# Seven of the 32 expert pairs' down products in three fp32r products each, and the silu written to SBUF

**Profile.** One profiled execution on the slowest core, in us unless ns is written; L12 is line 12 of the kernel. 1 busy time (PEld: TensorE's weight loads), 2 busy tenths in 40 slices (PEclk: granted clock), 3 DMA queues, 4 the chain that ended last, 5 costly groups with the idle time before them and its releaser, 6 DMA issues.

```text
span 578.8 us, 8146 instructions
## 1 busy us (share of the span) xinstructions
PE 565.6 (98%) x2370; PEld 388.2 (67%) x2370; DVE 383.0 (66%) x937; ACT 304.3 (53%) x619; POOL 242.8 (42%) x313
## 2 busy tenths in 40 slices
PE   6979999999999999999999999999999999999996
PEld 6747676667666775667756667667766667566763
DVE  4978576774867658656676766677486774865543
ACT  3963374834557354752648337492465734475332
POOL 4337515263172531645424651526417263172540
PEclk9989999999999999999999999999999999999999
DMA  7464325432255421554234532443325532155320
GB/s 258 161 203 147 127 74 172 165 134 102 78 187 193 151 76 69 190 188 161 73 112 146 191 128 74 157 157 137 123 74 191 182 120 99 49 195 202 137 82 18
DMA packets 28891, 79.34 MB, mean 137 GB/s; under 512 B 3120, under 2 KB 9648, under 8 KB 28592
## 3 DMA queue, kind: packets, MB, share of 16 engines
q1 hardware_dynamic: 28128, 78.53, 39.4%
q10 hardware_dynamic: 720, 0.30, 0.2%
HBM read 75.67 MB, written 3.15 MB: 136 GB/s over the span
## 4 chain that ended last, share of the span: by engine, by line
PE 94%; DMA 2%; ACT 2%; DVE 1%; issue 1%; POOL 0%; SPq 0%; PEldq 0%; DVEq 0%; ACTq 0%; POOLq 0%
PE bank L1195 38%; PE bank L1030 12%; PE bank L1032 12%; PE bank L1031 12%; PE bank L1138 5%; PE bank L1122 2%; PE bank L1142 2%; PE bank L1147 2%; PE bank L1092 1%; PE bank L1106 1%; PE bank L1114 1%; PE bank L1101 1%; PE bank L1093 1%; DMA cwb<-cw_rows 1%; DMA cw_rows<-cws 1%
## 5 line engine op out<-in xcount | busy, mean ns | idle before, releaser
L1195 PE MATMUL bank<-prod,dn 128*128 128x512 f32 x512 | 248.4, 595 | 0.0
L968 DVE TENSOR_TENSOR prod<-bank,cwb 128x512 f32<-128x512 f32 x256 | 171.7, 682 | 89.6 <-ACT bank L689 81.9
L689 ACT ACTIVATE bank<-bank 128x512 f32<-128x512 f32 x264 | 146.7, 580 | 50.1 <-PE bank L1032 48.7
L1030 PE MATMUL bank<-xl,up_hi 128*128 128x512 f32 x264 | 147.7, 560 | 3.7 <-DVE prod L968 3.4
L1195 PEld LDWEIGHTS bank<-prod,dn 128*128 128x128 f32 x512 | 96.0, 190 | 56.7 <-issue 41.8
L1032 PE MATMUL bank<-xh,up_hi 128*128 128x512 f32 x264 | 104.2, 395 | 0.0
L1031 PE MATMUL bank<-xh,up_lo 128*128 128x512 f32 x264 | 103.7, 393 | 0.0
L517 POOL TENSOR_TENSOR mix<-decay,smask 128x512 f32<-128x512 f32 x32 | 41.9, 1310 | 132.2 <-DVE smask L898 132.1
L506 POOL TENSOR_TENSOR spread_hi<-upper,da_hi 128x512 fp32r<-128x512 f32 x32 | 34.7, 1085 | 94.5 <-DVE da_lo L817 94.5
L1030 PEld LDWEIGHTS bank<-xl,up_hi 128*128 128x128 f32 x264 | 50.0, 189 | 30.7 <-issue 19.0
L1031 PEld LDWEIGHTS bank<-xh,up_lo 128*128 128x128 f32 x264 | 50.1, 190 | 23.5 <-issue 20.4
(11 more groups left out here) (140 smaller groups left out, 748.5 us busy)
## 6 DMA issues: line engine op xcount, KB each, us to landing
cwb<-cw_rows SPq DMA_DIRECT2D x127, 512.0 KB, 4.2
x_tok<-x SPq DMA_DIRECT2D x8, 256.0 KB, 2.8
dn<-w_down SPq DMA_DIRECT2D x2, 1024.0 KB, 12.0
x_res<-x_t SPq DMA_DIRECT2D x8, 256.0 KB, 2.6
out<-S SPq DMA_DIRECT2D x8, 256.0 KB, 4.4
landing<-w_up SPq DMA_DIRECT2D x3, 512.0 KB, 9.2
cw_rows<-cws SPq DMA_DIRECT2D x16, 64.0 KB, 2.1
prod<-w_up SPq DMA_DIRECT2D x1, 512.0 KB, 7.3
```

What stands on the lines that cost most here:

```text
L689: act.activation(hid[:, :], hid[:, :], ACT.Silu).then_inc(u_read.sem, 1)
L968: dve.tensor_tensor(prod[:, p % DEPTH, :], u_bank(b, p)[:, :], cwb[:, i % BLOCKS, k % 2, :], ALU.mult)\
L1030: pe.matmul(out_, lhs_hi, rhs_lo, start=start, stop=False)
L1195: pe.matmul(bank[Y_BANK][:, :], dn[:, k, :], prod[:, p % DEPTH, :], start=False, stop=(p == NP))\
```

**Starting point.**

| | before |
|---|---|
| median of three runs | 581.11 us (580.78 to 582.49) |
| profiled execution | 580.77 us |
| its span | 578.8 us |
| PE (TensorE) busy | 565.6 us, 98% |
| DVE (VectorE) busy | 383.0 us, 66% |
| ACT (ScalarE) busy | 304.3 us, 53% |
| POOL (GpSimd) busy | 242.8 us, 42% |

**Task.**

```python
# x: (8, 512, 128); D=128, E=64 experts, F=64, TOP_K=8
xn = _layernorm(x)
s = _L0_attn_ref(xn, ...)                  # input projections, convolution, chunked scan, W_out
shared = silu(xf @ Ws_up) @ Ws_down        # xf = xn in rows of 128
aff = xf @ centroids.T
_, idx = top_k(aff + expert_biases, 8)
w = sigmoid(take_along_axis(aff, idx))
w = w / (sum(w) + 1e-08)
cw = zeros((T, E)).at[arange(T)[:, None], idx].add(w)
h = silu(einsum('td,edf->etf', xf, W_up))  # every expert for every token
y = einsum('etf,efd->etd', h, W_down)
routed = einsum('etd,te->td', y, cw)
x = x + s * silu(shared + routed)
```

**Change tried.** Seven pairs (18, 20, 21, 26 to 29) get their down product as three fp32r products, as the up products are. ScalarE copies the weighted tile to an fp32r high part (`ph`) two steps behind, and VectorE (18, 20, 21) or GpSimd (26 to 29) subtracts it for the low part (`pl`) three steps behind. The down weights of these pairs are landed in a tile of their own during the first sequence and split by GpSimd. The silu goes to four tiles `hid` in SBUF instead of back to PSUM, so an up product waits for the silu of four pairs before rather than for the weighting. The residual lands in the tile of the pick matrices, and GpSimd's decay of the state is issued at another place.

```diff
+HIDS = 4
+DEPTH, PARTS = 7, 4
+LOW_BY_VECTOR = [18, 20, 21]
+LOW_BY_POOL = [26, 27, 28, 29]
+SPLIT = sorted(LOW_BY_VECTOR + LOW_BY_POOL)
...
+        def make_low(eng, b, p, done):
+            k = SPLIT.index(p)
+            high_ready.wait(eng, b, k)
+            after_parts_use(eng, b, k)
+            eng.tensor_tensor(pl[:, k % PARTS, :], prod[:, p % DEPTH, :], ph[:, k % PARTS, :].bitcast(F32),
+                              ALU.subtract).then_inc(done.sem, 1)
...
             def load_residual(b):
+                if first(b):
+                    sp.wait_ge(s_spread_by_pe, BY_PE)
+                sp.dma_start(x_res, x_t[bass.ds(b, 1), :, :].rearrange("a d t -> (a d) t")).then_inc(xres_landed, 16)
...
+            def land_down_of_split():
+                sp.wait_ge(s_split_lo, 2 + 2)
+                sp.dma_start(land_split.rearrange("p a t -> p (a t)"), w_down[:, (NP - NS) * D:]).then_inc(s_down[2], 16)
...
             # GpSimd, step p
+                    if p - 3 in LOW_BY_POOL:
+                        make_low(pool, b, p - 3, low_by_pool)
                     mixer.advance(p)
...
             Mixer(enter(0)).advance(LAST)
+            pool.wait_ge(s_down[2], 16)
+            pool.tensor_scalar(dn_hi[:, :, :], land_split, 1.0, None, ALU.mult).then_inc(s_down_parts, 1)
+            pool.wait_ge(s_down_parts, 1)
+            pool.tensor_tensor(dn_lo[:, :, :], land_split, dn_hi[:, :, :].bitcast(F32), ALU.subtract)\
+                .then_inc(s_down_parts, 1)
...
             def activate(b, p):
                 u_filled.wait(act, b, p)
-                hid = u_bank(b, p)
-                act.activation(hid[:, :], hid[:, :], ACT.Silu).then_inc(u_read.sem, 1)
+                after_weighted(act, b, p)
+                act.activation(hid[:, p % HIDS, :], u_bank(b, p)[:, :], ACT.Silu).then_inc(u_read.sem, 1)
...
+            def high(b, p):
+                k = SPLIT.index(p)
+                prod_ready.wait(act, b, p)
+                after_parts_use(act, b, k)
+                act.activation(ph[:, k % PARTS, :], prod[:, p % DEPTH, :], ACT.Copy).then_inc(high_ready.sem, 1)
...
             # ScalarE, step p
+                    if p - 2 in SPLIT:
+                        high(b, p - 2)
...
-                dve.tensor_tensor(prod[:, p % DEPTH, :], u_bank(b, p)[:, :], cwb[:, i % BLOCKS, k % 2, :], ALU.mult)\
+                dve.tensor_tensor(prod[:, p % DEPTH, :], hid[:, p % HIDS, :], cwb[:, i % BLOCKS, k % 2, :], ALU.mult)\
                     .then_inc(prod_ready.sem, 1)
...
             # VectorE, step p
+                    if p - 3 in LOW_BY_VECTOR:
+                        make_low(dve, b, p - 3, low_by_vector)
...
             # TensorE, up
-                after(prod_ready, pe, b, p - len(U_BANK)) if p >= len(U_BANK) else \
-                    prod_ready.wait_previous(pe, b, p - len(U_BANK) + NQ)
+                after(u_read, pe, b, p - len(U_BANK)) if p >= len(U_BANK) else \
+                    u_read.wait_previous(pe, b, p - len(U_BANK) + NQ)
...
             # TensorE, down
+                if p in SPLIT:
+                    k = SPLIT.index(p)
+                    wait_low(pe, b, p)
+                    if b == 0 and k == 0:
+                        pe.wait_ge(s_down_parts, 2)
+                    mm3(bank[Y_BANK][:, :], dn_hi[:, k, :], dn_lo[:, k, :], ph[:, k % PARTS, :], pl[:, k % PARTS, :],
+                        start=False, stop=False).then_inc(down_done.sem, 1)
+                    return
```

More of the change, by code:

```diff
@@ L25 @@
 RING = 3
-DEPTH = 7
+HIDS = 4
[3 more added lines that the diff above has]
+SPLIT = sorted(LOW_BY_VECTOR + LOW_BY_POOL)
 BLOCKS = 4
@@ L93, in build @@
         up_hi, up_lo = sb("up_hi", [P, NP + 1, P], F32R), sb("up_lo", [P, NP + 1, P], F32R)
-        dn = sb("dn", [P, NP, D])
+        NS = len(SPLIT)
+        ORDER = [p for p in range(1, NP + 1) if p not in SPLIT] + SPLIT
+        dn = sb("dn", [P, NP - NS, D])
+        dn_hi, dn_lo = sb("dn_hi", [P, NS, D], F32R), sb("dn_lo", [P, NS, D], F32R)
         ws_land = sb("ws_land", [P, D])
@@ L147, in build @@
         prod = sb("prod", [P, DEPTH, T])
+        hid = sb("hid", [P, HIDS, T])
+        ph, pl = sb("ph", [P, PARTS, T], F32R), sb("pl", [P, PARTS, T], F32R)
         shared = sb("shared", [P, T], F32R)
@@ L151, in build @@
         landing = sb("landing", [P, 3, NP // 4 * P])
-        x_res = sb("x_res", [P, T])
+        x_res = pick[:, :, :, :].rearrange("p a j t -> p (a j t)")
+        land_split = landing[:, 0, 0:NS * D].rearrange("p (a d) -> p a d", d=D)
         bank = [ctx.enter_context(nc.psum_tensor(f"bank{i}", [P, 512], F32)) for i in range(8)]
@@ L239, in build @@
         s_piece = [sem(f"up_weights_{i}_landed") for i in range(4)]
-        s_down = [sem(f"down_weights_{i}_landed") for i in range(2)]
+        s_down = [sem(f"down_weights_{i}_landed") for i in range(3)]
         s_const = sem("constants_made")
@@ L243, in build @@
         s_setup = sem("setup_made")
+        s_down_parts = sem("down_weight_parts_made")
         s_pick = sem("pick_matrices_made")
@@ L284, in build @@
         prod_ready = signal("weighted_hidden_ready", NQ)
+        high_ready = signal("high_part_ready", NS)
+        low_by_vector = signal("low_part_by_vector_ready", max(1, len(LOW_BY_VECTOR)))
+        low_by_pool = signal("low_part_by_pool_ready", max(1, len(LOW_BY_POOL)))
         shared_high_ready = signal("shared_high_part_ready", 1)
@@ L345, in after_use, with wait_low, after_parts_use, after_weighted @@
         def after_use(eng, b, p):
-            if p >= DEPTH:
-                down_done.wait(eng, b, p - DEPTH)
-            else:
-                down_done.wait_previous(eng, b, max(q for q in range(NQ) if (q - p) % DEPTH == 0))
+            q = p - DEPTH if p >= DEPTH else max(q for q in range(1, NQ) if (q - p) % DEPTH == 0)
+            b = b if p >= DEPTH else b - 1
+            if q in SPLIT:
+                wait_low(eng, b, q)
+            else:
+                down_done.wait(eng, b, q)
+        def wait_low(eng, b, p):
+            if p in LOW_BY_POOL:
+                low_by_pool.wait(eng, b, LOW_BY_POOL.index(p))
+            else:
+                low_by_vector.wait(eng, b, LOW_BY_VECTOR.index(p))
+        def after_parts_use(eng, b, k):
+            if k >= PARTS:
+                down_done.wait(eng, b, SPLIT[k - PARTS])
+            else:
+                down_done.wait_previous(eng, b, SPLIT[max(m for m in range(NS) if (m - k) % PARTS == 0)])
+        def make_low(eng, b, p, done):
[4 more added lines that the diff above has]
+                              ALU.subtract).then_inc(done.sem, 1)
+        def after_weighted(eng, b, p):
+            if p >= HIDS:
+                prod_ready.wait(eng, b, p - HIDS)
+            else:
+                prod_ready.wait_previous(eng, b, max(q for q in range(NQ) if (q - p) % HIDS == 0))
         def first(b):
@@ L407, in load_residual @@
             def load_residual(b):
-                sp.dma_start(x_res[:, :], x_t[bass.ds(b, 1), :, :].rearrange("a d t -> (a d) t")).then_inc(xres_landed, 16)
+                if first(b):
+                    sp.wait_ge(s_spread_by_pe, BY_PE)
+                sp.dma_start(x_res, x_t[bass.ds(b, 1), :, :].rearrange("a d t -> (a d) t")).then_inc(xres_landed, 16)
             def store_weights(b):
@@ L433, in window @@
                 spread_weights(b, range(BLOCKS, BLOCKS + 2))
+                if first(b):
+                    land_down_of_split()
                 if done is not None:
@@ L448, in land_down @@
             def land_down(i):
-                sp.dma_start(dn[:, i * HALF:(i + 1) * HALF, :].rearrange("p a t -> p (a t)"),
-                             w_down[:, i * HALF * D:(i + 1) * HALF * D]).then_inc(s_down[i], 16)
+                end = min((i + 1) * HALF, NP - NS)
+                sp.dma_start(dn[:, i * HALF:end, :].rearrange("p a t -> p (a t)"),
+                             w_down[:, i * HALF * D:end * D]).then_inc(s_down[i], 16)
+            def land_down_of_split():
+                sp.wait_ge(s_split_lo, 2 + 2)
+                sp.dma_start(land_split.rearrange("p a t -> p (a t)"), w_down[:, (NP - NS) * D:]).then_inc(s_down[2], 16)
             for n, (src, hi, lo) in enumerate(SPLITS):
@@ L467, in _ @@
             for s in (var_ready, rstd_ready, xw_ready, mix_ready, yg_ready, rs_ready, stated_ready,
-                      spread_ready):
+                      spread_ready, low_by_pool):
                 s.start(pool)
@@ L523, in chunk_inputs, with decay_state @@
                                        decay[:, j, :, P - 1:P].to_broadcast([P, H, HP]), ALU.mult).then_inc(xw_ready.sem, 1)
+                def decay_state(j):
+                    grown_ready.wait(pool, b)
+                    state_ready.wait(pool, b, j - 1)
+                    pool.tensor_tensor(state_d[:, j - 1, :].rearrange("p (h n) -> p h n", h=H),
+                                       state[0:N, j - 1, :].rearrange("p (h n) -> p h n", h=H),
```

(25 more changed lines are left out.)

**Forecast.** The prediction took TensorE's own work to bound the kernel: 581.1 less 9.0 us for the split pairs, less 1 for the up product's wait, plus 1.5 for the first sequence, gives 572.6 us, range 569.5 to 577.

**After the run.** Slower: a run takes 12.7% more time than it did.

The changed kernel took 656.06 us, median of four runs (652.59 to 656.86), against 581.66 us for the kernel before (580.78 to 582.49): a ratio of 1.1266 (95% interval 1.1227 to 1.1306), 12.7% slower.

The account below looks back on a forecast made before the run.

Parts of the forecast that it names:

- What bounds the kernel: Whole kernel: TensorE sets the time, so shortening its own work shortens the kernel, as long as operands come in time.
- The price of the swap: Down products on TensorE: 0.86 us in f32 against about 0.70 for three fp32r; 56 split pairs save 9.0 us together.
- Three or four steps from weighting to down product: Step schedule: pairs 20, 21 and 26 to 29 have three or four steps from weighting to their down product.
- The pair it did warn of, 18: Pair 18 has only two steps, its subtraction standing behind pair 21's weighting, so a short wait may appear there.
- The allowance of 0.5 us per sequence, half of it to show: TensorE's possible short wait at pair 18: at most 0.5 us per sequence, half of it expected not to show.
- Fits in the idle time: Added copies and subtractions per sequence, ScalarE 4 us, VectorE 2, GpSimd 5 in some 70 us, fit in idle time.
- the wait that it takes away: The up product's wait for the weighting goes; it cost 3.4 us before, of which 1 us is counted as gain.
- The strongest way to slower: ScalarE waits for VectorE's weighting; TensorE waits 1.5 us per sequence at pairs 26-29 and 18; 584 us; slower: 0.05.
- The first sequence: GpSimd waits for and splits late down weights, some 5 us before its first mix; may cost 1 to 2 us.

**Why the prediction was wrong.**

It forecast 572.6 us, 9 us faster; the kernel took 656.1 us, 74 us slower. Two causes were shown. Of one split pair (21) VectorE makes the low part, the subtraction's result, too late for TensorE, which then stands still and runs on at half its clock. And with the silu in SBUF the weighting has both its inputs there, so that VectorE and GpSimd hold each other up.

- The split without the silu's move took 623.6 us, 43 us over the kernel before.
- The silu's move without the split took 595.3 us, 15 us over it.
- Together they cost 74 us, 17 more than the sum. The waits for low parts hardly grew (TensorE waited 19.8 us for VectorE's, where the split alone has 19.4). Those for VectorE's copy of `cum` and for its routing did: 15.4 and 11.5 us, against 3.1 and none with the silu moved alone, and none of either with the split alone. Extra GpSimd work added to the kernel with the silu alone in SBUF made the same two waits 10.7 and 15.6 us. The split adds GpSimd work too, 32 subtractions; that these make the 17 us was not tried by itself.

**What bounds the kernel.** The prediction took TensorE as the bound and argued that shorter TensorE work makes a shorter kernel as long as operands come in time. The first half was right. The condition failed.

**The price of the swap: right.** An f32 down product takes 0.86 us and three fp32r products start 0.23 us apart (378.96, 379.19 and 379.42 us for pair 20, with the silu in PSUM). 56 pairs at 0.16 us are 9 us of TensorE work; they were saved, and lost many times over in waits.

**"Three or four steps from weighting to down product": the step that cost most.** Steps were counted from the pair's own weighting. But pair 21's subtraction stands at VectorE's step 24, behind the weighting of pair 24, and its down product at TensorE's step 24: it had no slack. VectorE was busy without a break between pair 20's subtraction (377.87 us, in one sequence of the split with the silu in PSUM) and pair 21's (381.37), with scan, routing and the weighting of pair 24. The silu of pair 24, behind two table loads of 1.28 us on ScalarE, was ready some 0.14 us before that weighting began and did not hold it. So TensorE stood still for 2.4 us in seven of the eight sequences, then ran at half its clock (granted 0.50), and VectorE waited 2.97 us for TensorE's next projection. With pair 21 left whole, the split without the silu's move took 595.5 instead of 623.6 us. In the two profiles TensorE's waits for VectorE's low parts fell from 19.4 to 2.7 us. From the mean clocks, 0.977 of 621.8 us and 0.996 of 593.5 us, about 29 and 5 us were run at half clock, which costs half of that: 12 us less. The two make 28.6 us, and less the 1.3 us that the whole product costs again 27.3; the spans differ by 28.3. The pair it did warn of, 18, cost 0.4 us per sequence.

**The allowance of 0.5 us per sequence, half of it to show.** It was mis-sized, and it did not even stand in the sum: the 1.5 us there are those of the first sequence, and half of 0.5 us in eight sequences would have been 2 us more. In one sequence of the split with the silu in PSUM, TensorE waited 2.8 us for low parts of VectorE, 0.9 for weightings, 0.5 for ScalarE's `decay` and 0.4 for GpSimd's low parts: 4.6 us, and the low clock comes on top. The sequences lay 75.05 us apart there and 68.98 before.

**"Fits in the idle time".** Busy shares were added up (4 us for ScalarE, 2 for VectorE, 5 for GpSimd per sequence). The added work does fit. But the engines take their instructions in order, and what counts is where a new instruction stands: with VectorE's subtraction ahead of a weighting instead of behind it, same work, the time fell from 623.6 to 603.2 us.

**The silu's move: its price was missing.** The prediction counted only the wait that it takes away, 1 us of 3.4. That wait stayed, 3.1 us long, in front of the down product, so 0.3 us at most were gained. The prediction did not ask from where VectorE then reads. A weighting with both inputs in SBUF and a GpSimd instruction that reads SBUF hold each other up: 89 of the 256 weightings took over 0.8 us (up to 2.60), all beside a GpSimd instruction, and before none of 256. The weighting's busy time rose from 171.7 to 236.9 us and the convolution's from 41.2 to 55.0; TensorE then waited 15.4 us for VectorE's copy of `cum` and 11.5 us for its routing, waits that neither the split alone nor the kernel before has. Added GpSimd work that cost 13.4 us with the silu in PSUM cost 56.1 us with it in SBUF.

**The strongest way to slower** that was named (ScalarE held up by VectorE's weighting two steps back, TensorE waiting 1.5 us per sequence for pairs 26 to 29 and 18, 584 us) had the wrong pairs and far too small a price. In the split with the silu in PSUM TensorE waited 0.8 us per sequence for those pairs; the 2.4 us were for pair 21, and it was VectorE's own order that held it. What the trace of before could have shown is how the two engines hold each other up: the convolution's taps, with two SBUF inputs, had a mean of 859 ns; the 30 of 48 that met no GpSimd instruction took at most 0.75 us, and 11 took over 0.9.

**The first sequence.** GpSimd's splitting of the late weights was priced at 1 to 2 us. Up to the second sequence's first down product (the shared expert's) the split with the silu in PSUM lost 5.5 us and the changed kernel 8.0, less than in each sequence after it (6.1 and 9.5). So the splitting shows no cost of its own in the time, though one weighting beside it took 2.60 us in the changed kernel. There the last sequence, up to the end, lost another 7.1 us.

**What stays open.** With six pairs split and the silu in PSUM the kernel is still 13.8 us slower than before. A sequence takes 2.05 us more, and four waits of TensorE are seen in one (0.9 for a weighting, 0.5, 0.4 and 0.4). Each wait costs more than its length: with the subtraction ahead of the weighting, the products around a wait of 1.34 us start 1.73 and 0.31 us apart, where they start 0.23 us apart without one, 1.58 us lost, so 0.24 more. By this estimate the four cost 3.2 us, and less the saving of 0.98 that is 2.2, about what was measured. Not shown is what lies behind the three waits that aren't for pair 18. The other parts of the change (the tile of the residual, the place of GpSimd's decay, the weights landed later) stand in every kernel with the split and were never run alone. Nor was it tried whether some subset of the pairs wins.

**What to carry to other kernels.**

Where a part made by another engine is needed in a full, in-order schedule, don't count steps from its input: name the instructions in front of it on its own engine, add up their times, and ask what each of them waits for. Before a tile moves from PSUM to SBUF, ask whether its reader on VectorE then has two SBUF inputs, and how busy GpSimd is at that time. When the bounding engine has no gaps, one wait of some 2 us per round can cost nearly twice its length: here the one of 2.4 us cost 4.2 us per sequence (75.05 less 71.03 us between sequences, and the 0.16 us saved), 1.7 of it through the clock behind the wait.

**What the runs showed of the hardware that was not expected.**

A VectorE instruction with two SBUF inputs and a GpSimd product of 128x512 that reads SBUF share their time: the pair advances every 1.45 us, where alone their starts lie 0.6 to 0.7 and 1.0 us apart. It slows both; a GpSimd product (128x256, into `yg`) went from 731 to 1229 ns in the mean.

With the split and the silu in PSUM a TensorE wait of 2.39 us was followed by a stretch at a granted clock of 0.50, in each of seven sequences; in the changed kernel one of some 2.1 us together with one of 1.04 us was, as often. With VectorE's subtraction put ahead of the weighting, a wait of 1.34 us was not. The wait of 2.37 us for pair 21 stands in seven sequences of the changed kernel: behind the first (it ends at 83.6 us) the granted clock fell to 0.50 as well, behind the six others it stayed at 1.00. So the length of the wait alone does not decide. The Trainium skill, TensorE: Matmul & The Clock Gate, section "HAM oscillation — how this bites in real kernels", tells of a kernel that waits some 3 to 5 us for its data again and again and falls to the lower clock after each wait. The trace of the split with the silu in PSUM agrees, with shorter waits and a mean clock of 0.977; behind six of the seven waits of 2.37 us in the changed kernel the clock did not fall.
